# Local attention layers: scores moved to the end of TensorE's step, v's third matmul behind the turned outputs

## The chip, the cores and the metric

The kernel runs on one core of one Trainium2 chip. The metric is the device time of one execution in microseconds (us); the kernel before took 5188.2 us (median of 3 runs, 5182.22 to 5189.37). The core's engines each work through a queue of their own: TensorE (PE, with its weight loads as PEld), ScalarE (ACT), VectorE (DVE), GpSimd (POOL) and SyncE (SP, which issues most DMAs). They meet at semaphores.

## The reference

Four blocks run one after the other on x of 16 sequences x 256 tokens x 128 channels, each followed by a residual sum and a layer norm: attention with relative positions, the local layers, causal attention, and a mixture of experts. The change is in the local layers: six layers, each a local attention with 16 heads of 64 and windows of 32 tokens, and a gated feed-forward.

```python
def local_attention(q, k, v):                  # windows of 32 queries, 64 keys
    sim = jnp.einsum('bhwie,bhwje->bhwij', bq, bk2) * QK_SCALE
    sim = jnp.where(mask, -jnp.finfo(sim.dtype).max, sim)
    attn = jax.nn.softmax(sim, -1)
    return jnp.einsum('bhwij,bhwje->bhwie', attn, bv2)

def attn_layer(x, Wqkv, qs, ksc, Wo):
    q, k, v = jnp.split(x @ Wqkv, 3, -1)
    q, k = l2norm(q) * qs, l2norm(k) * ksc     # by head, then rotated by position
    return local_attention(q, k, v) @ Wo

for i in range(6):
    x = attn_layer(shift_tokens(x), ...) + x
    x = ffn_layer(shift_tokens(x), ...) + x    # layer norm, W1, a * gelu(gate), W2
```

## The kernel before, in words

Each local layer takes the 16 sequences one after the other; one sequence through one layer is a pass. A pass has four steps (j = 0 to 3): two halves of the heads, each for two tiles of 128 tokens. The steps are pipelined across each other by hand: in step j, TensorE projects q, k and v of step j+4, turns q and k of step j+2 (transposes), computes scores of step j+2, multiplies the probabilities of step j+1 with the values, and puts the turned outputs of step j through wo. The feed-forward of the sequence before is spread over the same steps: its output in step 0 (line 1607), its normalised rows turned in step 1 (1631), the first gate matmuls, then the last in step 2 (1608, 1622), the first values in step 3 (1610). Step 3 also turns the next x (1617 to 1620).

Each engine has its own `one_pass`, an order written out by hand, and executes it strictly in that order. TensorE's order is in lines 1590 to 1631, ScalarE's in 1757 to 1803, VectorE's in 1931 to 1957, GpSimd's in 1362 to 1385, SyncE's in 1209 to 1232. What the steps of the argument touch:

- TensorE: `project_qk` (1454; first and last matmuls in lines 1447 to 1452), `turn_qk` (1426; 1436), `project_v` (1467), three matmuls into `bank_c`, the third of which releases v's copy, `turn_outputs` (1476; 1482), which waits for q's copy because it writes to the same bank, `turn_probs` (1487; 1496), which waits for k's copy, the exponentials and the mask, `scores` (1501; 1515), `through_wo` (1520; 1534), which writes to `bank_c` and so waits for v's copy, and for the copy of the turned outputs, and before its last matmul for the copy of the turned probabilities, and `outputs` (1538; 1544), the products with the values.
- ScalarE: `exps` (1721; 1724) waits for VectorE's subtraction; then `guess_norms` (1730, 1732), `mask` (1736) written into the banks of the scores, `squares` (1701) of the projections, `turned_qk` (1688, 1690), `values` (1704; 1710), which copies v out of `bank_c`, `turned_outputs` (1719), `turned_probs` (1715). In step 2 it changes to gelu's table (1696), puts the mask behind q's and k's copies, has the gelus (1754) and changes back (1766). In step 1 it copies the feed-forward's normalised and turned rows (1748); in step 3 the next x (1683, 1684).
- VectorE: `rotate` (1859 to 1866) waits for the squares; then `maxima` (1878) and `less_maxima` (1882) of the scores, `floor_squares` (1872), `normalise` (1896, 1898) of the outputs, and `residual` (1889).
- SyncE: `windows` (1184) waits for v's copy and loads the windows of v into `v_win`, which `outputs` reads three steps later; behind these stand the loads of the next x (`fetch_x`) and the shifted x (`shift_x`).

The scores of a step don't wait in their own name where the loop is full (`behind`, line 1506): the waits of `turn_probs`, which comes right before, cover them. Loops over the middle twelve sequences of a layer are hardware loops, the other passes are written out; the code has 95 full passes, one that fills the pipeline and one that empties it.

Of the kernel before, what the change touches and what calls it, by code (L numbers as in the profile page):

```python
# [128 lines left out]
def build_program(nc, T, out):  # L129
    ctx = ExitStack()  # L130
    with ctx:
# [106 lines left out]
        with ExitStack() as st:  # L238
# [9 lines left out]
            values = sb(st, "a_values", [P, LT, 2, VCHAIN])  # L248
# [799 lines left out]
        with ExitStack() as st:  # L1048
# [105 lines left out]
            with nc.Block() as block:  # L1154
# [262 lines left out]
                def _(pe):  # L1417
# [24 lines left out]
                    def by_high(r, s, i, new_layer):  # L1442
                        hg, ts = s % SEQ // 2, slice(s % 2 * P, s % 2 * P + P)
                        if new_layer is not None and s % 2 == 0:

                            pe.wait_ge(w_low, new_layer * 6 + (3 * hg + i + 1))
                        nc.tensor.matmul(r, xT_hi[:, ts], w_hi[:, piece(hg, i)], start=True, stop=False)  # L1447
                        nc.tensor.matmul(r, xT_hi[:, ts], w_lo[:, piece(hg, i)], start=False, stop=False)  # L1448

                    def by_low(r, s, i):  # L1450
                        hg, ts = s % SEQ // 2, slice(s % 2 * P, s % 2 * P + P)
                        return nc.tensor.matmul(r, xT_lo[:, ts], w_hi[:, piece(hg, i)], start=False, stop=True)  # L1452
# [11 lines left out]
                        by_high(bank[0], s, 1, new_layer)  # L1464
                        by_low(bank[0], s, 1).then_inc(qk_full, 1)

                    def project_v(s, m, new_layer):

                        if not isinstance(m, int) or m > 5:
                            pe.wait_ge(x_added, m - 5)  # L1470
                        elif m > 1:
                            pe.wait_ge(v_done, m - 1)
                        by_high(bank_c, s, 2, new_layer)
                        by_low(bank_c, s, 2).then_inc(v_full, 1)

                    def turn_outputs(m, queries):
# [113 lines left out]
                    def one_pass(part, l, b, x_follows=True, ffn=True, output=True, new_layer=None, new_wo=None,  # L1590
                                 new_ffn=None):
                        ok = lambda step: valid(part, step)
                        n = l * B + b
                        f = n - 1
                        for j in SLOTS[part]:
                            m = n * SEQ + j + 1
                            if part == "first" and j == -SEQ:
                                turn_x(0)
                            if ok(j + 4):
                                project_qk(part, n, j + 4, m + 4, ok(j + 3), new_layer)  # L1600
                            if ok(j + 2):
                                turn_qk(j + 2, m + 2)
                            if ok(j + 4):
                                project_v(j + 4, m + 4, new_layer)
                            if j == 0 and output:
                                ffn_output(n - 2)
                            if j == 2 and ffn:
                                first_gates(f, new_ffn)
                            if j == 3 and ffn:
                                first_values(f)  # L1610
                            if ok(j):
                                turn_outputs(m, ok(j + 2))
                            if ok(j + 1):
                                turn_probs(j + 1, m + 1, ok(j + 2))
                            if ok(j + 2):
                                scores(j + 2, m + 2, ok(j) and ok(j + 1))
                            if j % SEQ == SEQ - 1 and x_follows:

                                pe.wait_ge(t_done, m + 4)
                                turn_x(n + (j + 5) // SEQ)  # L1620
                            if j == 2 and ffn:
                                last_gate_and_value(f)
                            if ok(j):
                                through_wo(n, j, m, ok(j + 4), ok(j + 1), new_wo)
                            elif ok(j + 1):
                                windows_loaded(pe, j + 1, n + (j + 1) // SEQ + 1)
                                pe.wait_ge(p_out, m + 1)
                            if ok(j + 1):
                                outputs(j + 1)
                            if j == 1 and ffn:  # L1630
                                turn_xn(f)
# [31 lines left out]
                def _(act):  # L1663
# [53 lines left out]
                    def turned_outputs(m):  # L1717
                        act.wait_ge(oT_full, m)
                        nc.scalar.copy(oT[:, :, :], bank_a.rearrange("p (a i) -> p a i", a=4)).then_inc(oT_out, 1)  # L1719
# [37 lines left out]
                    def one_pass(part, l, b, x_follows=True, ffn=True, last_front=False, new_ffn=None):  # L1757
# [3 lines left out]
                        for j in SLOTS[part]:  # L1761
# [15 lines left out]
                                turned_qk(j + 2, m + 2)  # L1777
                            if ok(j + 2) and gates_follow:
                                mask(j + 2)
                            if ok(j + 4):  # L1780
                                values(part, n, j + 4, m + 4)
                            if j == 2 and new_ffn is not None:
                                act.wait_ge(w1_ld, (new_ffn + 1) * (16 * N_W1))
                            if j == 2 and ffn:
# [1 line left out]
                                gated(f, 1)  # L1786
                            if ok(j):
                                turned_outputs(m)
                            if ok(j + 1):
                                turned_probs(m + 1)  # L1790
                            if last_front and j == 1:
# [982 lines left out]
```

## Time and profile before

| what | value |
|---|---|
| median of 3 runs | 5188.2 us (5182.22 to 5189.37) |
| the profiled execution | 5190.46 us, of which 5188.7 us is the span from first to last instruction |
| TensorE's mean granted clock over the span | 0.974 |
| busy time over the span | PE 4809.2 us (93%), DVE 3830.0 (74%), ACT 3400.6 (66%), POOL 2676.4 (52%) |
| matmuls in the span | 84978 |

The busy share of an engine is a mean over stages: first attention up to about 1135 us, local layers to about 4260 us, then causal attention and the experts. What the local layers are bound by is read in their stretch alone. In an order of time, each line gives an instruction or a run of equal ones: its start, its length, and in brackets how long its engine had been idle before it, and for whom. Matmuls are pipelined: the length of a block contains the time in which its last matmul empties, so what a block takes of TensorE's queue is the distance from its start to the next start.

### The profile page before, as it was taken

The numbers are of one execution on the slowest core, as the hardware profiler recorded it, in microseconds if no ns is written. First come the engines' busy times: TensorE is split into PE (matmuls) and PEld (weight loads), VectorE is DVE, ScalarE is ACT, GpSimd is POOL, SyncE is SP. The second block draws the span as 40 slices with busy tenths as digits, with TensorE's granted clock in tenths as the row PEclk, the third lists the DMA queues.
The fourth block names the chain that finished last, engine by engine and source line by source line (L and its number), as shares of the span: only waits on it lengthen the run. The fifth ranks groups of instructions, "written<-read, shape, count | busy, mean of one in ns | idle before, by whom it ended". The sixth has DMA issues, their size and how long they took to land. (4 is left out here: it accounts for less than half of the span.)

```text
span 5188.7 us, 210326 instructions
## 1 busy us (share of the span) xinstructions
PE 4809.2 (93%) x84978; PEld 3960.3 (76%) x84978; DVE 3830.0 (74%) x7791; ACT 3400.6 (66%) x6983; POOL 2676.4 (52%) x3403
## 2 busy tenths in 40 slices
PE   6999999989999999999999999999999998788879
PEld 4888888877888788878887788878887886455557
DVE  4777777868888788878887788878887886455543
ACT  2333333337778777777777777777787776566664
POOL 1221222227667666766667666766676664222212
PEclk8999999999999999999999999999999999899889
DMA  1000000013222322232223222332222222000000
GB/s 45 8 8 8 8 8 8 8 38 85 69 68 68 90 69 68 69 87 70 68 68 87 70 68 68 74 84 68 68 74 73 67 69 53 1 0 0 0 0 17
DMA packets 422085, 254.09 MB, mean 49 GB/s; under 512 B 201104, under 2 KB 418734, under 8 KB 420799
## 3 DMA queue, kind: packets, MB, share of 16 engines
q1 hardware_dynamic: 415008, 234.97, 18.8%
q10 hardware_dynamic: 6688, 13.45, 0.8%
q8 instruction: 304, 4.98, 0.4%
q14 instruction: 85, 0.70, 0.0%
HBM read 25.08 MB, written 4.25 MB: 6 GB/s over the span
## 5 line engine op out<-in xcount | busy, mean ns | idle before, releaser
L1313 POOL TENSOR_TENSOR b_rot<-b_t 128x1024 f32<-128x1024 f32 x384 | 907.8, 2364 | 251.8 <-DVE b_t L1861 251.5
L1859 DVE TENSOR_TENSOR b_t<-psum,b_cosg 128x1024 f32<-128x1024 f32 x384 | 469.3, 1222 | 437.0 <-ACT b_sq L1701 429.4
L1329 POOL TENSOR_TENSOR b_qk<-b_rot,b_rnorm 128x1024 f32<-128x1024 f32 x384 | 730.8, 1903 | 41.7 <-issue 0.2
L1447 PE MATMUL psum<-b_w_hi,b_xT_parts 128*128 128x512 f32 x1152 | 524.4, 455 | 27.5 <-issue 18.2
L1701 ACT ACTIVATE b_sq<-psum 128x1024 f32<-128x1024 f32 x384 | 391.4, 1019 | 121.9 <-PE psum L1452 119.6
L1866 DVE TENSOR_REDUCE b_ss_floor<-b_sq 128x16 f32<-128x1024 f32 x384 | 463.9, 1208 | 0.0
L1452 PE MATMUL psum<-b_w_hi,b_xT_parts 128*128 128x512 f32 x1152 | 456.8, 397 | 0.0
L1448 PE MATMUL psum<-b_w_lo,b_xT_parts 128*128 128x512 f32 x1152 | 453.4, 394 | 0.2 <-issue 0.2
L1534 PE MATMUL psum<-shared,b_oT 128*128 128x128 f32 x3072 | 425.2, 281 | 0.8 <-ACT b_oT L1719 0.8
L774 ACT ACTIVATE a_probs<-psum,a_nbias 128x256 f32<-128x256 f32 x512 | 195.4, 487 | 347.5 <-DVE a_nbias L864 347.5
L1436 PE MATMUL psum<-ident,b_qk 128*128 128x128 f32 x3072 | 403.7, 274 | 13.9 <-DVE b_o L1898 13.8
L1436 PEld LDWEIGHTS psum<-ident,b_qk 128*128 128x128 f32 x3072 | 357.5, 141 | 75.5 <-DVE b_o L1898 24.8
L475 POOL TENSOR_TENSOR a_k_diag<-a_k_parts,a_head_rows 128x1024 fp32r<-128x1024 f32 x64 | 119.8, 1894 | 570.9 <-PE psum L622 531.6
L1534 PEld LDWEIGHTS psum<-shared,b_oT 128*128 128x128 f32 x3072 | 379.9, 191 | 27.1 <-issue 1.2
L1724 ACT ACTIVATE b_pr<-b_pr 128x512 f32<-128x512 f32 x384 | 241.6, 629 | 208.0 <-DVE b_pr L1882 192.6
L1898 DVE TENSOR_TENSOR b_o<-psum,b_rs 128x256 f32<-128x256 f32 x768 | 325.9, 424 | 26.4
L1544 PE MATMUL psum<-b_v_win,b_prT 64*32 64x65 f32 x24576 | 338.5, 225 | 4.8 <-issue 4.6
L1515 PE MATMUL psum<-b_kT,b_qTs 64*32 64x64 f32 x24576 | 333.5, 224 | 0.0
L1317 POOL TENSOR_TENSOR b_rn_step<-b_ss,b_rn_guess 128x16 f32<-128x16 f32 x384 | 85.0, 221 | 471.9 <-ACT b_rn_guess L1732 471.7
L1561 PE MATMUL psum<-b_xnT,b_w 128*128 128x256 f32 (+1 forms) x1152 | 307.0, 389 | 17.4 <-DVE b_hid L1922 2.9
L1515 PEld LDWEIGHTS psum<-b_kT,b_qTs 64*32 64x32 f32 x24576 | 270.8, 105 | 61.2 <-issue 49.3
L1544 PEld LDWEIGHTS psum<-b_v_win,b_prT 64*32 64x32 f32 x24576 | 273.9, 105 | 53.3 <-issue 6.9
(276 smaller groups left out, 12360.7 us busy)
## 6 DMA issues: line engine op xcount, KB each, us to landing
b_v_win<-b_v SPq DMA_DIRECT2D x2304, 65.0 KB
b_v_win<-b_v SPq DMA_DIRECT2D x1152, 32.5 KB
oa<-XR SPq DMA_DIRECT2D x1024, 2.0 KB
xcur<-X SPq DMA_DIRECT2D x111, 128.0 KB, 4.3
shared<-in_L_ffn_Wqkv_dram ACTq DMA_DIRECT2D x6, 1536.0 KB
b_x_shifted<-X SPq DMA_DIRECT2D x96, 64.0 KB
b_x_shifted<-X SPq DMA_DIRECT2D x96, 63.5 KB
shared<-in_L_ffn_Wo_dram SPq DMA_DIRECT2D x10, 256.0 KB, 3.4
```

What stands on the lines that cost most here:

```text
L1313: nc.gpsimd.tensor_tensor(rot[:, i, :, :], t1[:, i, :, :], t2[:, i, :, :], ALU.add).then_inc(rot_done, 1)
L1329: nc.gpsimd.tensor_tensor(qk[:, i, :, :], rot[:, i, :, :], rnorm[:, i, :, None].broadcast_to((P, 16, BD)), ALU.mult).then_inc(qk_done, 1)
L1436: last = nc.tensor.transpose(r[:, p * P:(p + 1) * P], qk[:, s % 2, a * 8 + 2 * p:a * 8 + 2 * p + 2, :].rearrange("p h d -> p (h d)"), iden ...
L1447: nc.tensor.matmul(r, xT_hi[:, ts], w_hi[:, piece(hg, i)], start=True, stop=False)
L1448: nc.tensor.matmul(r, xT_hi[:, ts], w_lo[:, piece(hg, i)], start=False, stop=False)
L1452: return nc.tensor.matmul(r, xT_lo[:, ts], w_hi[:, piece(hg, i)], start=False, stop=True)
L1515: last = nc.tensor.matmul(bank[3 + j][qs, p * 2 * WIN:(p + 1) * 2 * WIN], qTs[at, p, qs], kT[at, p, keys], start=False, stop=(p == 3), ski ...
L1534: last = nc.tensor.matmul(bank_c[:, 0:D], oT[:, p, :], wo[:, 4 * (s % SEQ // 2) + p, :], start=(p == 0), stop=(p == 3))
L1544: last = nc.tensor.matmul(r[qs, p * (BD + 1):(p + 1) * (BD + 1)], prT[at, p, qs], v_win[at, s % NV, c, p, :], start=(p == 0), stop=(p == 3 ...
L1701: nc.scalar.activation(sq[:, :], psum[:, 0:2, :].rearrange("p a c -> p (a c)"), ACT.Square).then_inc(sq_done, 1)
L1859: nc.vector.tensor_tensor(t14, x4, tab(cosg, slice(0, BD), BD), ALU.mult)
L1866: nc.vector.tensor_reduce(ss_floor[:, t, :, 0], sq[:, :].rearrange("p (h d) -> p h d", d=BD), AX.X, ALU.add).then_inc(ss_done, 1)
```

## The change

TensorE's `project_v` is cut in two: the first two matmuls stay where they were, the third (`project_v_by_low`) moves behind the turned outputs. The scores move from behind the turned probabilities to behind `through_wo`, right ahead of the products with the values; in step 3 the turning of the next x, and in step 2 the last gate matmuls, so come ahead of the scores. On ScalarE v's copy moves from behind q's and k's copies (in step 2 behind the mask) to behind the copy of the turned outputs, in step 2 also behind the two gelus. VectorE's, GpSimd's and SyncE's orders stay.

```diff
@@ TensorE @@
-                    def project_v(s, m, new_layer):
+                    def project_v_by_high(s, m, new_layer):
 
                         if not isinstance(m, int) or m > 5:
                             pe.wait_ge(x_added, m - 5)
                         elif m > 1:
                             pe.wait_ge(v_done, m - 1)
                         by_high(bank_c, s, 2, new_layer)
+
+                    def project_v_by_low(s):
                         by_low(bank_c, s, 2).then_inc(v_full, 1)
@@ TensorE, one_pass @@
                             if ok(j + 4):
-                                project_v(j + 4, m + 4, new_layer)
+                                project_v_by_high(j + 4, m + 4, new_layer)
                             if j == 0 and output:
                                 ffn_output(n - 2)
...
                             if ok(j):
                                 turn_outputs(m, ok(j + 2))
+                            if ok(j + 4):
+                                project_v_by_low(j + 4)
                             if ok(j + 1):
                                 turn_probs(j + 1, m + 1, ok(j + 2))
-                            if ok(j + 2):
-                                scores(j + 2, m + 2, ok(j) and ok(j + 1))
                             if j % SEQ == SEQ - 1 and x_follows:
 
                                 pe.wait_ge(t_done, m + 4)
...
                             elif ok(j + 1):
                                 windows_loaded(pe, j + 1, n + (j + 1) // SEQ + 1)
                                 pe.wait_ge(p_out, m + 1)
+                            if ok(j + 2):
+                                scores(j + 2, m + 2, ok(j) and ok(j + 1))
                             if ok(j + 1):
                                 outputs(j + 1)
@@ ScalarE, one_pass @@
                                 mask(j + 2)
-                            if ok(j + 4):
-                                values(part, n, j + 4, m + 4)
                             if j == 2 and new_ffn is not None:
                                 act.wait_ge(w1_ld, (new_ffn + 1) * (16 * N_W1))
                             if j == 2 and ffn:
...
                                 gated(f, 1)
                             if ok(j):
                                 turned_outputs(m)
+                            if ok(j + 4):
+                                values(part, n, j + 4, m + 4)
                             if ok(j + 1):
                                 turned_probs(m + 1)
```

## Rows read from the trace of the kernel before

**Rows 1.** Windows: PE, PEld, DVE, ACT, POOL busy us, clock, DMA; stage, two stretches.

```profile
1160.00:4200.00 3040.00, 2921.06 (x60954) 2435.03 (x60957) 2448.99 (x5253) 2372.32 (x4647) 2134.79 (x2767) 1.00 0.29 73
2862.00:2868.50 6.50, 4.20 (x146) 3.53 (x146) 4.02 (x10) 2.69 (x6) 3.13 (x6) 1.00 0.21 57
2868.50:2875.30 6.80, 6.14 (x19) 4.66 (x18) 4.61 (x12) 5.32 (x11) 6.04 (x8) 0.50 0.35 88
```

**Rows 2.** Groups by line, 1160 to 4200 us: busy, mean ns | idle before.

```profile
L1701 ACT ACTIVATE b_sq<-psum 128x1024 f32<-128x1024 f32 x363 | 369.9, 1019 | 111.9 <-PE psum L1452 109.7
```

**Rows 3.** TensorE in order of time, one pass: start, length, line, tiles [idle].

```profile
1407.38 0.49 PE L1447 MATMUL psum<-b_w_hi,b_xT_parts 128*128 128x512 f32 x1 [0.25 <-issue]
...
1409.65 0.47 PE L1447 MATMUL psum<-b_w_hi,b_xT_parts 128*128 128x512 f32 x1
...
1410.43 1.50 PE L1584 MATMUL psum<-b_w,b_hid 128*128 128x128 f32 x12
1411.77 0.60 PE L1482 MATMUL psum<-ident,b_o 128*128 128x128 f32 x4
1412.21 0.60 PE L1496 MATMUL psum<-ident,b_pr 128*128 128x128 f32 x4
1412.74 0.86 PE L1515 MATMUL psum<-b_kT,b_qTs 64*32 64x64 f32 x64
1413.53 1.16 PE L1534 MATMUL psum<-shared,b_oT 128*128 128x128 f32 x8
...
1421.68 0.86 PE L1544 MATMUL psum<-b_v_win,b_prT 64*32 64x65 f32 x64
...
1427.35 0.66 PE L1482 MATMUL psum<-ident,b_o 128*128 128x128 f32 x4 [0.61 <-ACT b_qTs L1688]
...
1429.58 1.09 PE L1561 MATMUL psum<-b_xnT,b_w 128*85 128x256 f32 x4
1430.51 1.05 PE L1534 MATMUL psum<-shared,b_oT 128*128 128x128 f32 x8
1431.49 0.86 PE L1544 MATMUL psum<-b_v_win,b_prT 64*32 64x65 f32 x64
...
1440.55 0.49 PE L1447 MATMUL psum<-b_w_hi,b_xT_parts 128*128 128x512 f32 x1 [0.25 <-issue]
```

**Rows 4.** ScalarE in order of time, the same pass.

```profile
1423.42 0.62 ACT L1724 ACTIVATE b_pr<-b_pr 128x512 f32<-128x512 f32 x1
...
1425.81 1.00 ACT L1701 ACTIVATE b_sq<-psum 128x1024 f32<-128x1024 f32 x1
...
1428.66 0.87 ACT L1754 ACTIVATE b_gel<-psum,b_b 128x256 f32<-128x256 f32 x2
1429.38 0.62 ACT L1719 COPY b_oT<-psum 128x512 f32<-128x512 f32 x1
...
1432.49 0.63 ACT L1724 ACTIVATE b_pr<-b_pr 128x512 f32<-128x512 f32 x1
...
1433.98 1.02 ACT L1701 ACTIVATE b_sq<-psum 128x1024 f32<-128x1024 f32 x1
1434.90 0.58 ACT L1688 COPY b_qTs<-psum 128x512 f32<-128x512 f32 x1
...
1435.84 0.62 ACT L1710 COPY b_v<-psum 128x512 f32<-128x512 f32 x1
```

**Rows 5.** VectorE in order of time, the same pass, step 3 and after.

```profile
1435.04 1.22 DVE L1859 TENSOR_TENSOR b_t<-psum,b_cosg 128x1024 f32<-128x1024 f32 x1 [0.78 <-ACT b_sq L1701]
...
1436.78 0.68 DVE L1861 TENSOR_TENSOR b_t<-psum,b_sing 128x512 f32<-128x512 f32 x1
...
1438.50 0.68 DVE L1878 TENSOR_REDUCE b_m_own<-psum 128x8 f32<-128x512 f32 x1
1439.21 0.69 DVE L1882 TENSOR_TENSOR b_pr<-psum,b_m_own 128x512 f32<-128x512 f32 x1
...
1441.09 0.42 DVE L1898 TENSOR_TENSOR b_o<-psum,b_rs 128x256 f32<-128x256 f32 x1
```

## The prediction

> **What bounds the kernel now.** I read the busy times by stage first, then the groups of instructions by line, then one regular pass of the local layers in order of time on TensorE, ScalarE and VectorE. In the stage of the local layers TensorE is busy for 2921 of 3040 us at the full granted clock (2.4 GHz); no other engine passes 2450 us [rows 1]. So TensorE's own queue sets the pace. A pass (four steps, one sequence through one layer) runs from one first projection to the next, 1407.38 to 1440.55: 33.17 us [rows 3]. The stage holds 363 squares, one a step, so its mean pass is 3040 / 363 x 4 = 33.50 us [rows 1, 2]: passes are almost all alike, and 0.33 us of a mean pass are stalls of a few irregular ones. There are 95 full loop passes in the code (2 + 5 x 16 + 13); only these are counted.
>
> ScalarE and VectorE have idle time in each step, but they stand in a ring with TensorE. ScalarE works strictly in its written order: exponentials (which wait for VectorE's subtraction), norms, mask, squares, the copies of q, k, v, of the turned outputs and of the turned probabilities. In the kernel before the scores leave TensorE ahead of the product with wo and the product with values, so VectorE's maxima and subtraction run beside these: the maxima start at 1438.50, and the products with values only 0.86 + 0.25 us (their length and the end of the loop) ahead of 1440.55, at 1439.44 [rows 3, 5]. The change takes this lead away. The question is how long the ring becomes.
>
> **The change part by part.** Let S be the start of the exponentials in a step. All durations are of the regular pass.
>
> The plain ring, which every step has. Squares start at S+1.49 (1432.49 to 1433.98), q's copy 0.92 later, and it lasts 0.58: q is out at S+2.99 [rows 4]. TensorE's turning of the outputs waits for that. A hop from ScalarE to TensorE takes 0.05 (gelu's end 1428.66 + 0.87 = 1429.53, matmul 1429.58) [rows 3, 4], and the four transposes last 0.66 after a wait (1427.35) [rows 3]: S+3.70. A hop of 0.04 (squares' end 1435.00, rotation 1435.04) [rows 4, 5] brings the copy of the turned outputs to S+3.74. **Here the change moves v's copy behind it**: it starts a spacing of two copies later (1434.90 to 1435.84 is 0.94 for two, so 0.47) and lasts 0.62 [rows 4]: v is out at S+4.83. The product with wo waits for it, since both use one bank: S+4.88. It takes 0.98 (1430.51 to 1431.49) [rows 3], and **only then come the scores**, at S+5.86. From their start to the next exponentials: 0.86 for the scores [rows 3], a hop of 0.03 to 0.04, maxima to subtraction 0.71, subtraction 0.69 [rows 5], a hop of 0.04, in all 2.33. The next S is at 8.20. Nothing in this ring can run ahead: each member waits for the one before it, or stands behind it in its engine's order.
>
> Step 0 has the output of the feed-forward in front of the turned outputs, so TensorE itself is late. Its projection starts at S - 2.33 + 0.79 (scores to next block) + 0.86 + 0.25 (values, and the end of the loop, shown as idle at 1407.38) = S - 0.43. From there to the turned outputs are 4.39 us (1407.38 to 1411.77), less the third of v's matmuls that moves, 0.78 / 3 = 0.26 (1409.65 to 1410.43) [rows 3]: S+3.70 in place of S+3.04, and 0.60 in place of 0.66 for the turning. Step 0: 8.20 + 0.66 - 0.06 = 8.80.
>
> Step 1 ends with the feed-forward's normalised rows: they are turned behind the products with values, and their copy stands on ScalarE ahead of the exponentials, which so follow the start of these products by 1.74 (1421.68 to 1423.42) [rows 3, 4]. Products at S+5.86+0.79, so the next S is at 6.65 + 1.74 = 8.39.
>
> Step 2 has gelu's table load and two gelus. From S = 1423.42: squares at +2.39, gelus at +5.24, copy of the turned outputs at +5.96 [rows 4]. v's copy no longer stands between mask and gelus, so these two come 0.47 earlier: 4.77 (done 5.64) and 5.49. v is out at 5.49 + 0.47 + 0.62 = 6.58. TensorE's last gate matmuls follow the gelus at 5.69 and take 0.93 (1429.58 to 1430.51) [rows 3], to 6.62. So wo at 6.63, scores at 7.61, next S at 9.94. The table load back stands between the last gelu and the next exponentials and fits in this wait.
>
> Step 3 turns the next x, and this waits for VectorE's rotation: squares end at S+1.49+1.02, the rotation starts 0.04 later and its third product ends 2.42 after its start (1435.04 to 1436.78 + 0.68) [rows 4, 5]: S+4.97. Before, the turning came behind the scores; now TensorE arrives earlier and waits. Four transposes at 0.44 (1411.77 to 1412.21) [rows 3] put wo at 5.46 in place of 4.88. Step 3: 8.20 + 0.58 = 8.78.
>
> Pass after: 8.80 + 8.39 + 9.94 + 8.78 = 35.91 us, **2.74 more** than 33.17; over 95 passes 260 us. The irregular stalls (0.33 x 95 = 31 us) lie in part on TensorE alone, which now has slack; I let half go: 16 us. Sum +244 us.
>
> What the move gives TensorE. Scores and products with values use the same small tiles. The product with wo lasts 1.16 behind the scores and 1.05 behind full-size matmuls, and turned probabilities take 0.53 to the next start ahead of scores where turned outputs take 0.44 ahead of other transposes [rows 3]: 0.20 us a step less. The third of v's matmuls alone between transposes is not in the trace: between 0.26 (a third of v's block) and 0.35 (that and one more change of 0.09); I take 0.35, since it stands between transposes, which leaves 0.11. In my sum this is worth nothing: TensorE then waits for v's copy. The Trainium skill speaks for the change here: "TensorEngine Tiling (Array Packing)", section Tiling Modes, says that a change of tiling mode drains the engine. The trace agrees that a change costs something, at the 0.09 to 0.11 us of the two places above.
>
> What hides the rest. v's third matmul ends some 0.2 us before v's copy could start in any case; if it came later, each 0.1 us adds 38 us. VectorE's order is kept, so the normalisation of the outputs now stands behind maxima and subtraction of scores that come late. Its last product ends at most 2.30 us after the subtraction's start (1439.21 to 1441.09 + 0.42) [rows 5], at S+1.57. TensorE needs it for k's turnings, 0.44 us ahead of v's block, which is 2.27 behind the projection's start (1407.38 to 1409.65) [rows 3]: at S+1.40 in step 0, S+1.15 in the others (no loop end). So k's turnings can wait 0 to 0.4 us. In step 1 this is paid out of TensorE's wait for q's copy (it could turn outputs at S - 0.68 + 2.79 = S+2.11, q is out at 2.99); in step 0 there is no such cover, and it costs up to 0.17 x 95 = 16 us, which I put in the range. GpSimd's chain and SyncE's queue are moved past nothing: SyncE's window loads wait for v's copy, which comes about 1 us later in its step (step 3: S+4.83 in place of 1435.84 + 0.62 - 1432.49 = 3.97 [rows 4]), and behind them stand the loads of x and of shifted x; the windows are used three steps later, over 24 us, so I count nothing.
>
> **The rivals.** (a) *The chain*, as above: 5190.5 (profiled execution, of a span of 5188.7) + 244 = 5434; the median before is 2.3 lower, so 5432. With hops 0.02 shorter or longer (5 a step) it moves by 38 us, with none or all of the irregular stalls, or with the late k in step 0, by 16 each: 5380 to 5490.
>
> (b) *TensorE stays the bound and the change is faster.* If ScalarE's and VectorE's idle time absorbs the later scores, each step is shorter by the 0.11 us above: 0.11 x 4 x 95 = 42 us, 5146. For it: TensorE is 96% busy and both others below 81% [rows 1]. It decides when the ring is under TensorE's step, a mean of 8.29; the plain ring alone is 8.20, but all four extras would then have to vanish. Against it: step 2's ring is 9.94 with table load, gelus and two copies in one order. The page's rule named above gives this result too.
>
> (c) *Part of the ring is hidden*: the extras of steps 0, 1 and 3 (0.60, 0.19, 0.58) don't add to it: 1.37 x 95 = 130 less; 5302. Against it: the waits behind them are written out.
>
> (d) *The granted clock falls.* In one irregular pass TensorE was busy for 4.20 of 6.50 us (2862 to 2868.5), and the next 6.8 us ran at half (1.2 GHz) [rows 1]. After the change TensorE waits in each pass, at most about 1 us at one place. One such fall doubles the 2.8 us from projection to turned outputs, about 1 us of which is slack: 1.9 us; in every second pass 90 us more, 5522. Against it: waits of this size stand in the trace (0.61 at 1427.35 [rows 3]) and the stage is at full clock.
>
> **How the numbers follow.** (a) 0.80, (b) 0.05, (c) 0.05, (d) 0.08, no change 0.02 (a tie of gain and ring). A measurement of this kernel tells about 0.2% from no change. Faster 0.05, same 0.02, slower 0.93. The range takes in (a), and most of (d) and of what lies between (a) and (c): 5350 to 5520.
>
> **What would show it.** Right: ScalarE's exponentials wait for the subtraction in steps 0, 2 and 3, about 3.0, 1.2 and 1.9 us each; VectorE's maxima wait for the scores in nearly all steps, 400 to 500 us (now next to nothing); the product with wo waits for v's copy in steps 0 and 1 (about 0.6 each); the turning of x waits for the rotation; TensorE's busy share of the stage falls to 88 to 90%; steps of 8.8, 8.4, 9.9, 8.8. Wrong: TensorE still back to back; maxima that don't wait; half-clock stretches in the stage (then (d)).

## The result and the profile after

The kernel after takes 5483.55 us (median of 4 runs, 5480.52 to 5492.9) against 5187.62 (5182.22 to 5189.37): 1.0575 times the time before, with a 95% interval of 1.0557 to 1.0594. The forecast was 5432 us, with a range of 5350 to 5520: slower, as forecast, by 296 us in place of 244. The profiled span grew by 295.1 us, from 5188.7 to 5483.8.

The page of the kernel after, first the busy times, then five groups of instructions (busy time, mean ns of one | idle time of the engine before them, and what ended it):

```profile
PE 4840.5 (88%) x84978; PEld 3927.4 (72%) x84978; DVE 3842.8 (70%) x7791; ACT 3381.7 (62%) x6983; POOL 2675.1 (49%) x3403
...
L1728 ACT ACTIVATE b_pr<-b_pr 128x512 f32<-128x512 f32 x384 | 241.7, 629 | 605.2 <-DVE b_pr L1886 605.2
L1882 DVE TENSOR_REDUCE b_m_own<-psum 128x8 f32<-128x512 f32 x384 | 265.4, 691 | 479.7 <-PE psum L1517 479.7
...
L1536 PE MATMUL psum<-shared,b_oT 128*128 128x128 f32 x3072 | 436.1, 285 | 96.0 <-ACT b_v L1714 94.5
...
L1536 PEld LDWEIGHTS psum<-shared,b_oT 128*128 128x128 f32 x3072 | 373.0, 191 | 171.7 <-ACT b_v L1714 162.4
...
L1546 PE MATMUL psum<-b_v_win,b_prT 64*32 64x65 f32 x24576 | 380.7, 228 | 41.2 <-issue 41.1
```

TensorE's work is the same (84978 matmuls), but now it waits. The first four groups are one ring: the exponentials (L1728) wait for the subtraction (L1886), whose maxima (L1882) wait for the scores (L1517), which stand behind the product with wo (L1536), which waits for v's copy (L1714). The last, 41 us ahead of the products with values that end with "issue", belongs to no ring; it comes up again below.

The stage of the local layers, 1160 to 4200 us, answers to [rows 1]:

```profile
1160.00:4200.00 3040.00, 2696.46 (x55819) 2196.92 (x55820) 2254.53 (x4817) 2158.68 (x4260) 1960.08 (x2541) 0.99 0.27 67
```

TensorE is busy for 2696 of 3040 us, 88.7%. No engine is near its limit any more; what bounds the stage is a chain of waits. One regular pass on TensorE in order of time (start, length, line, tiles, [idle before]) answers to [rows 3]:

```profile
1401.22 0.49 PE L1447 MATMUL psum<-b_w_hi,b_xT_parts 128*128 128x512 f32 x1 [0.28 <-issue]
...
1405.38 0.60 PE L1484 MATMUL psum<-ident,b_o 128*128 128x128 f32 x4
1405.73 0.48 PE L1452 MATMUL psum<-b_w_hi,b_xT_parts 128*128 128x512 f32 x1
1406.05 0.60 PE L1498 MATMUL psum<-ident,b_pr 128*128 128x128 f32 x4
1407.14 1.16 PE L1536 MATMUL psum<-shared,b_oT 128*128 128x128 f32 x8 [0.49 <-ACT b_v L1714]
1408.23 0.80 PE L1517 MATMUL psum<-b_kT,b_qTs 64*32 64x64 f32 x60
...
1409.78 0.50 PE L1447 MATMUL psum<-b_w_hi,b_xT_parts 128*128 128x512 f32 x1
...
1422.78 0.66 PE L1484 MATMUL psum<-ident,b_o 128*128 128x128 f32 x4 [0.81 <-ACT b_qTs L1692]
...
1424.53 1.09 PE L1563 MATMUL psum<-b_xnT,b_w 128*85 128x256 f32 x4 [0.42 <-ACT b_gel L1758]
1425.49 1.16 PE L1536 MATMUL psum<-shared,b_oT 128*128 128x128 f32 x8
1426.58 0.80 PE L1517 MATMUL psum<-b_kT,b_qTs 64*32 64x64 f32 x60
...
1433.93 0.65 PE L1422 MATMUL psum<-ident,b_x_parts 128*128 128x128 f32 x4 [0.70 <-DVE b_t L1865]
1434.42 1.06 PE L1536 MATMUL psum<-shared,b_oT 128*128 128x128 f32 x8
...
1437.24 0.49 PE L1447 MATMUL psum<-b_w_hi,b_xT_parts 128*128 128x512 f32 x1 [0.25 <-issue]
```

The pass lasts 1437.24 - 1401.22 = 36.02 us, 2.85 more than the 33.17 before. v's third matmul (L1452) alone between two transposes takes 0.32 to the next start (1405.73 to 1406.05). ScalarE in the same pass, its exponentials and the copies of v, answers to [rows 4]:

```profile
1401.69 0.64 ACT L1728 ACTIVATE b_pr<-b_pr 128x512 f32<-128x512 f32 x1 [1.96 <-DVE b_pr L1886]
...
1406.50 0.59 ACT L1714 COPY b_v<-psum 128x512 f32<-128x512 f32 x1
...
1410.58 0.64 ACT L1728 ACTIVATE b_pr<-b_pr 128x512 f32<-128x512 f32 x1 [3.00 <-DVE b_pr L1886]
...
1418.86 0.62 ACT L1728 ACTIVATE b_pr<-b_pr 128x512 f32<-128x512 f32 x1
...
1424.81 0.63 ACT L1714 COPY b_v<-psum 128x512 f32<-128x512 f32 x1
...
1428.93 0.63 ACT L1728 ACTIVATE b_pr<-b_pr 128x512 f32<-128x512 f32 x1 [1.36 <-DVE b_pr L1886]
...
1433.08 0.59 ACT L1714 COPY b_v<-psum 128x512 f32<-128x512 f32 x1
...
1437.75 0.63 ACT L1728 ACTIVATE b_pr<-b_pr 128x512 f32<-128x512 f32 x1 [1.96 <-DVE b_pr L1886]
```

From one exponentials to the next: 8.89, 8.28, 10.07, 8.82 us in steps 0 to 3. These distances, as medians over the passes from 1300 to 4200 us, are called the steps below (8.86, 8.29, 10.07, 8.82 for the kernel after).

**Where the 295 us are.** From the first projection of the local layers to the end of their last products with values are 3235.2 us before and 3522.9 after, 287.6 more, of which 95 x 2.85 = 271 are the longer regular pass. What lies outside rose by 7, from 1953.4 to 1960.9; in the thirteen kernels of this case it lies between 1952.3 and 1962.9, and it is 1953.7 in `scores_alone` and 1960.2 in `v_split_alone` (both below), so it doesn't follow the scores' place. So 271 us are the regular pass (forecast: 260), 17 are irregular (forecast: -16), and 7 lie outside.

**The irregular part.** Of the 95 full passes 72 run in hardware loops, the other 23 are written out. In written-out passes, and in first turns of the six hardware loops, TensorE now stalls in the middle of the products with values. TensorE in order of time, in a written-out pass and in a loop's first turn, and the DMA queues from 1194 to 1197.3 us (packets, MB, share of 16 engines):

```profile
1194.66 0.46 PE L1546 MATMUL psum<-b_v_win,b_prT 64*32 64x65 f32 x24
1197.33 0.64 PE L1546 MATMUL psum<-b_v_win,b_prT 64*32 64x65 f32 x38 [2.20 <-issue]
...
1280.00 0.59 PE L1546 MATMUL psum<-b_v_win,b_prT 64*32 64x65 f32 x36
1282.43 0.44 PE L1546 MATMUL psum<-b_v_win,b_prT 64*32 64x65 f32 x26 [1.84 <-issue]
```

```profile
q1 hardware_dynamic: 225, 0.18, 22.9%
q8 instruction: 1, 0.02, 2.8%
```

It waits for no semaphore there, and the code has no wait between these matmuls. What ends the stall is the landing of a packet of instructions. That queue moves 16 KB packets (4.98 MB in 304 on the page); the one in this window runs from 1194.54 to 1196.03, and TensorE goes on 1.3 us later. Counted as distances of over 0.35 us from one weight load to the next inside scores and products, before has 10 such stalls (7.4 us in all) and after 27 (47.0 us): 21 in written-out passes (36.3 us) and 6 in first turns of loops (10.7 us), none in a later turn. Over all thirteen kernels of this case these are 245, 173 in written-out passes and 72 in first turns, and every one ends 1.19 to 1.62 us after the landing of an instruction packet. In the passes of the kernel after that are of these two kinds, a packet comes about every 7 us, and only 6% of the time lies at that distance behind a landing, so chance doesn't do this. A loop's first turn loads its code as written-out code is loaded: 35 packets start in the six first turns, 2 in the 66 later ones. In a regular pass of a hardware loop, 1402 to 1438 us, the DMA queues show no instruction packet at all, and no stall. So where the expectations below call the stalls those of written-out passes alone, they leave out the loops' first turns.

### The profile page after: what moved, and what is told of

It reads as the page before. It is cut to its first block and busy times, and to the rows that moved or that the text cites. A ratio compares the mean times of both kernels' runs of the same rounds, so it can differ in the third digit from the quotient of the medians.

```text
span 5483.8 us, 210326 instructions
## 1 busy us (share of the span) xinstructions
PE 4840.5 (88%) x84978; PEld 3927.4 (72%) x84978; DVE 3842.8 (70%) x7791; ACT 3381.7 (62%) x6983; POOL 2675.1 (49%) x3403
## 3 DMA queue, kind: packets, MB, share of 16 engines
q8 instruction: 304, 4.98, 0.4%
## 5 line engine op out<-in xcount | busy, mean ns | idle before, releaser
L1728 ACT ACTIVATE b_pr<-b_pr 128x512 f32<-128x512 f32 x384 | 241.7, 629 | 605.2 <-DVE b_pr L1886 605.2
L1882 DVE TENSOR_REDUCE b_m_own<-psum 128x8 f32<-128x512 f32 x384 | 265.4, 691 | 479.7 <-PE psum L1517 479.7
L1447 PE MATMUL psum<-b_w_hi,b_xT_parts 128*128 128x512 f32 x1152 | 528.0, 458 | 31.2 <-issue 21.1
L1536 PE MATMUL psum<-shared,b_oT 128*128 128x128 f32 x3072 | 436.1, 285 | 96.0 <-ACT b_v L1714 94.5
L1536 PEld LDWEIGHTS psum<-shared,b_oT 128*128 128x128 f32 x3072 | 373.0, 191 | 171.7 <-ACT b_v L1714 162.4
L1452 PE MATMUL psum<-b_w_hi,b_xT_parts 128*128 128x512 f32 x1152 | 491.0, 426 | 0.8 <-issue 0.8
L1436 PE MATMUL psum<-ident,b_qk 128*128 128x128 f32 x3072 | 436.6, 282 | 25.0 <-DVE b_o L1902 24.6
L1436 PEld LDWEIGHTS psum<-ident,b_qk 128*128 128x128 f32 x3072 | 344.1, 142 | 147.1 <-DVE b_o L1902 93.0
L1546 PE MATMUL psum<-b_v_win,b_prT 64*32 64x65 f32 x24576 | 380.7, 228 | 41.2 <-issue 41.1
L1546 PEld LDWEIGHTS psum<-b_v_win,b_prT 64*32 64x32 f32 x24576 | 313.7, 105 | 45.1 <-issue 44.2
L1484 PE MATMUL psum<-ident,b_o 128*128 128x128 f32 x1536 | 241.8, 280 | 102.6 <-ACT b_qTs L1692 102.5
```

Of the source, the lines that this page charges most:

```text
L1436: last = nc.tensor.transpose(r[:, p * P:(p + 1) * P], qk[:, s % 2, a * 8 + 2 * p:a * 8 + 2 * p + 2, :].rearrange("p h d -> p (h d)"), iden ...
L1536: last = nc.tensor.matmul(bank_c[:, 0:D], oT[:, p, :], wo[:, 4 * (s % SEQ // 2) + p, :], start=(p == 0), stop=(p == 3))
L1546: last = nc.tensor.matmul(r[qs, p * (BD + 1):(p + 1) * (BD + 1)], prT[at, p, qs], v_win[at, s % NV, c, p, :], start=(p == 0), stop=(p == 3 ...
```

## The experiments

The theory: the ring of the prediction, with v's copy, wo and scores in it. The rivals: v's move alone does it; TensorE's own extras; the clock. Regular passes are read from projection to projection, as the sum of the medians of the four steps (33.15 before, 36.05 after; the medians of whole passes are 33.22 and 36.06, 2.84 apart).

**One half each.** In `v_split_alone` the scores go back behind the turned probabilities; `scores_alone` is the kernel before with only the scores moved.

```diff
 v_split_alone, against after
                                 turn_probs(j + 1, m + 1, ok(j + 2))
+                            if ok(j + 2):
+                                scores(j + 2, m + 2, ok(j) and ok(j + 1))
 scores_alone, against before
                                 pe.wait_ge(p_out, m + 1)
+                            if ok(j + 2):
+                                scores(j + 2, m + 2, ok(j) and ok(j + 1))
                             if ok(j + 1):
                                 outputs(j + 1)
```

> The kernel after, with the scores put back behind the turned probabilities; v's third matmul and v's copy stay behind the turned outputs. Theory (the ring through the late scores is the cost): scores leave early again, v's copy ends before TensorE is through with turned outputs, v's third matmul, turned probabilities and scores (2.1 us, the two copies need 1.8), so the product with wo hardly waits for it; what is left is a matmul alone between transposes, up to 0.1 us a step where TensorE has no other wait: 5190 to 5230 us. Rival (v's late copy is the main cost): most of the loss stays, about 5400 us, with long waits of the product with wo for v's copy.

> The kernel before, with the scores alone moved ahead of the products with values; v's three matmuls and v's copy stay where they were. Theory (ring): wo waits only for the copy of the turned outputs, 0.49 us earlier in the plain ring; step 0 gains 0.2 (TensorE has v's third matmul in front again), step 1 gains 0.5, step 2 loses 0.46 (v's copy in front of the gelus), step 3 stays, set by the rotation: 0.2 to 0.3 us a pass less than after, about 5460 us (5430 to 5480). Rival (v's late copy is the main cost): near before, 5200 to 5260 us.

`v_split_alone` took 5218.07 us, 1.004 (1.0027 to 1.0052) times before, with a regular pass of 33.31. `scores_alone` took 5521.71, 1.0631 (1.0607 to 1.0656), with 36.15. So the scores' place makes nearly all of the loss, and that v's copy is the main part falls. Yet `scores_alone` missed its range (5430 to 5480): its step 2 is 0.54 longer than that of after (10.52 against 9.98, projection to projection), near the 0.46 expected, since v's copy stands between mask and gelus again. But step 1 is only 0.28 shorter where 0.5 was expected, and the clock falls. TensorE in order of time in one of its regular passes, and windows of it (us, busy PE, PEld, DVE, ACT, POOL, granted clock, DMA share, GB/s):

```profile
1457.21 0.66 PE L1482 MATMUL psum<-ident,b_o 128*128 128x128 f32 x4 [0.58 <-ACT b_qTs L1688]
1457.71 0.81 PE L1496 MATMUL psum<-ident,b_pr 128*128 128x128 f32 x4
1459.45 1.83 PE L1561 MATMUL psum<-b_xnT,b_w 128*85 128x256 f32 x4 [0.92 <-ACT b_gel L1754]
```

```profile
1452.00:1459.70 7.70, 6.20 (x66) 4.70 (x53) 5.43 (x12) 6.82 (x14) 5.80 (x9) 1.00 0.21 52
1459.70:1463.10 3.40, 3.40 (x28) 2.67 (x34) 0.56 (x1) 2.41 (x4) 1.86 (x1) 0.50 0.33 81
```

Two waits, 0.58 and 0.92 us, and then 3.4 us at half the clock; the last gate matmuls take 1.83 where they took 1.09 in [rows 3]. The local layers have 31 such stretches, 25 of them behind these two waits, in passes of every kind. After waits 0.81 and 0.42 in the same places and stays at full clock there; it has 9 stretches, one while the pipeline fills and 8 behind a stall of 1.7 to 2.2 us for instructions, in written-out passes and first turns. So rival (d) is real, but it is v's move that keeps it away from the change.

**A member of the ring taken out.** ScalarE's mask goes behind q's and k's copies in every step, which takes it out of the way from the exponentials to q's copy; once in the kernel after, once in the kernel before as a control.

```diff
-                            if ok(j + 2) and not gates_follow:
-                                mask(j + 2)
...
-                            if ok(j + 2) and gates_follow:
+                            if ok(j + 2):
                                 mask(j + 2)
```

> The kernel after, with ScalarE's mask copy behind q's and k's copies in every step, as step 2 has it. TensorE's work and order are unchanged. Theory (ring): the mask's 0.59 us leave the way from the exponentials to the squares and to q's copy: steps 1 and 3 (whose turning of x waits for the rotation) shorter by 0.4 to 0.6 each, step 0 (TensorE late itself) and step 2 about unchanged: 0.85 to 1.1 us a pass, 80 to 105 us less than after, 5380 to 5405 us. Rival (TensorE's own queue is still what counts, with dearer switches): no change, 5484 us.

> The kernel before, with ScalarE's mask copy behind q's and k's copies in every step. Control of the run after with the same edit. Theory: before, TensorE's queue is the bound and the ring has slack; q's copy comes earlier, which TensorE waits for only in step 1 (0.19 us), the mask later, which turned probabilities wait for: within 20 us of before, 5170 to 5210 us. Rival (the mask's place is worth 0.5 us a step by itself): 5100 us or less.

`after_mask_late` took 5457.6 us, 1.0504 (1.0482 to 1.0527); the control 5212.9, 1.0031 (1.002 to 1.0042). Where TensorE bounds, the mask's late place costs some 17 us against the runs of before taken with it; where the ring does, it brings 26 us (37 by the ratios). That is far less than the 80 to 105 expected. Step 3 got 0.39 shorter and step 1 0.16, but steps 0 and 2 stayed: in step 0 TensorE itself is late, in step 2 the mask was already behind. In step 1 two things take the mask's gain: k's turnings wait 0.28 for VectorE's normalisation, which TensorE's wait for q's copy no longer covers, and the mask itself, moved only behind k's copy, still stands ahead of the copies of the turned outputs and of v, which follow it without a wait (starts 1411.47, 1411.99, 1412.47 in one pass). So the edit moves the mask within the ring more than it takes it out. The regular pass, 36.05 to 35.46, makes 56 us, and the stalls for instructions ate a part (61.3 us, from 47.0).

**A member added.** A second copy of the turned outputs into a tile that nothing reads, ahead of the copy, in after and in before.

```diff
                         act.wait_ge(oT_full, m)
+                        nc.scalar.copy(spare[:, :, :], bank_a.rearrange("p (a i) -> p a i", a=4))
                         nc.scalar.copy(oT[:, :, :], bank_a.rearrange("p (a i) -> p a i", a=4)).then_inc(oT_out, 1)
```

> The kernel after, with one more ScalarE copy (the turned outputs, into a tile that nothing reads) ahead of the copy of the turned outputs: ScalarE's queue is 0.47 us longer at that place in every step, nothing else changes. Theory (ring): v's copy and with it wo, scores, maxima and exponentials come 0.47 later in steps 0 and 1, 0.43 in step 2 (behind the last gates), and not at all in step 3, where the product with wo waits for the next x anyway: 1.37 us a pass, 130 us, 5610 us (5585 to 5630). Rival (TensorE is the bound, with dearer switches): ScalarE has 2 to 3 us of idle time a step, no change, 5484 us.

> The kernel before with the same extra copy, the control. Theory: the scores are out already, the turned probabilities' copy has 0.6 to 0.7 us before wo's last matmul waits for it; at most 0.25 us in one step a pass gets through: 5187 to 5210 us. Rival (the copy costs its 0.47 us a step in this kernel too): about 5360 us.

After: 5648.89 us, 1.0876 (1.0858 to 1.0895). Before: 5229.39, 1.0064 (1.0046 to 1.0082). ScalarE of `after_copy_twice` in order of time, step 0:

```profile
1410.49 0.59 ACT L1724 COPY b_spare<-psum 128x512 f32<-128x512 f32 x1 [0.78 <-PE psum L1485]
1410.97 0.59 ACT L1725 COPY b_oT<-psum 128x512 f32<-128x512 f32 x1
1411.45 0.60 ACT L1715 COPY b_v<-psum 128x512 f32<-128x512 f32 x1
```

One more copy moves the next by 0.48, and the steps grow by 0.46, 0.49, 0.49 and 0.01: a copy ahead of v's goes straight into the ring, except in step 3, where the turning of x waits longer anyway. That is 1.45 x 95 = 138 us, and 15 more of stalls, of the 165 measured (130 expected; 5648.89 lies above the range of 5585 to 5630). In before the same copy costs 33 us in all, where at most about 20 were expected: it lengthens step 2 by 0.26 and step 1 by 0.16, so the copies' way was not all free there either.

**The turning of x behind the scores.** In step 3 the scores wait behind a turning that waits for the rotation. Does it help to let them pass?

```diff
                             if ok(j + 2):
                                 scores(j + 2, m + 2, ok(j) and ok(j + 1))
+                            if j % SEQ == SEQ - 1 and x_follows:
+
+                                pe.wait_ge(t_done, m + 4)
+                                turn_x(n + (j + 5) // SEQ)
                             if ok(j + 1):
                                 outputs(j + 1)
```

> The kernel after, with the turning of the next x in step 3 behind the scores, as before had it. It takes the wait for VectorE's rotation out of the ring of step 3 (0.58 us in the forecast). Theory: TensorE's wait at the turning of x goes, wo and scores come 0.5 us earlier in step 3, but ScalarE's two copies of the next x now end some 0.3 us after the subtraction and hold the exponentials, and the values come 0.5 us later, which step 0 sees: step 3 shorter by 0.1 to 0.3 us, step 0 longer by 0.1 to 0.2: 5460 to 5490 us. Rival (the wait for the rotation is what step 3 costs, all of it): 55 us less, 5430 us.

No: 5528.76 us, 1.0641 (1.0623 to 1.0659). Step 3 got 0.26 shorter, as expected, but step 0 grew by 0.61 where 0.1 to 0.2 was expected. ScalarE and TensorE at the end of step 3, in order of time:

```profile
1436.94 0.58 ACT L1687 CAST b_xT_parts<-psum 64x512 fp32r<-64x512 f32 x1 [2.13 <-PE psum L1422]
1437.53 0.58 ACT L1688 CAST b_xT_parts<-psum 64x510 fp32r<-64x510 f32 x1
1438.13 0.63 ACT L1728 ACTIVATE b_pr<-b_pr 128x512 f32<-128x512 f32 x1
```

```profile
1438.24 0.49 PE L1447 MATMUL psum<-b_w_hi,b_xT_parts 128*128 128x512 f32 x1 [0.55 <-ACT b_xT_parts L1688]
```

The wait moved on: ScalarE's casts of the next x now come late, ahead of the exponentials in its order, and the next projection waits for them.

**Loops and written-out passes apart.** v is moved everywhere; the scores are late only in the 72 passes of the hardware loops, or only in the 23 others.

```diff
 late_in_loops
-                            if ok(j + 2):
+                            if ok(j + 2) and isinstance(b, int):
                                 scores(j + 2, m + 2, ok(j) and ok(j + 1))
...
+                            if ok(j + 2) and not isinstance(b, int):
+                                scores(j + 2, m + 2, ok(j) and ok(j + 1))
 late_written_out: the two conditions exchanged
```

> v's third matmul and v's copy moved as in the kernel after, in all passes; the scores late only in the hardware loops (72 of the 95 passes), and early, as before, in the 23 passes written out. Theory (ring in every pass, 36.05 - 33.31 = 2.74 us each over v_split_alone; the stalls inside the products with values come from late scores in written-out passes): 5187 + 21 (v split alone) + 72 x 2.74 = 5405 us (5390 to 5425), stalls no more than before (at most 12, under 10 us). Rival (the stalls belong to the written-out passes whatever the scores' place, and something slower elsewhere set them off): over 20 stalls stay, 5440 us.

> The complement: scores late only in the 23 passes written out, early in the hardware loops. Theory: 5187 + 21 + 23 x 2.74 = 5271 us from the ring, and 25 to 40 us from some 25 stalls: 5296 to 5311 us. Rival (stalls cost nothing, they fall into the ring's waits): 5271 us; rival (no stalls): 5271 us and under 12 of them.

`late_in_loops`: 5401.6 us, 1.0402 (1.0385 to 1.042), that is 212 more than before, where 72 x 2.85 = 205. `late_written_out`: 5288.37, 1.0183 (1.0166 to 1.02), that is 99 more, where 23 x 2.85 = 66: the other 33 us are mostly irregular (v's move makes the loops' passes some 0.1 us longer), and the time is 8 us under the range expected. The products with values on the pages of the two:

```profile
L1546 PE MATMUL psum<-b_v_win,b_prT 64*32 64x65 f32 x24576 | 367.6, 227 | 12.5 <-issue 12.3
```

```profile
L1546 PE MATMUL psum<-b_v_win,b_prT 64*32 64x65 f32 x24576 | 352.8, 226 | 41.3 <-issue 41.3
```

12.3 us of stalls in the first, 41.3 in the second (41.1 in after). Counted by weight loads as above, `late_in_loops` has 10 stalls, 15.1 us where under 10 were expected: 12.1 of these are in the loops' first turns, whose scores are late. `late_written_out` has 24, 46.4 us, 23 of them in written-out passes. So the stalls belong to the scores' late place wherever code is loaded.

**A pause ahead of the products.** In written-out passes alone, 4 or 9 extra matmuls into a bank that is free there, between scores and products.

```diff
+                    def gap(m):
+
+                        pe.wait_ge(t_done, m)
+                        for _ in range(4):
+                            nc.tensor.matmul(bank[1][:, 0:P], ident[:, :], ident[:, :], start=True, stop=True)
...
                                 scores(j + 2, m + 2, ok(j) and ok(j + 1))
+                            if isinstance(b, int) and ok(j + 1) and ok(j + 2) and ok(j + 4):
+                                gap(m + 4)
                             if ok(j + 1):
                                 outputs(j + 1)
```

> The kernel after, with four more matmuls (128x128, 8 records, about 1 us, into a bank whose content has been used) between scores and products with values, in the passes written out alone (about 24 of 95); the hardware loops are as in after. The question is the 27 stalls of 1 to 2.5 us (47 us) inside the products with values, all in written-out passes. Theory (256 tile instructions in a row outrun TensorE's supply of instructions): with a pause between the two blocks, as the product with wo gave it before, at most 10 stalls of under 10 us in all are left; the time moves little, since the pause itself costs 1 to 2 us in each of these passes: 5460 to 5510 us. Rival (late loads or another wait of these passes): the stalls stay, over 20 of them, and the time is 5510 us or more.

> after_gap with nine matmuls in the pause in place of four, some 1.9 us in place of 0.9. after_gap left as many stalls as after (27), but 29.6 us in place of 47.0. Theory (what the products wait for comes at a time of its own, and a pause in front eats into the stall): 0.9 us more of pause takes most of the rest, under 12 us in all and fewer than 15. Rival (a stall of its own length per written-out step, whatever stands in front): near 30 us again.

`after_gap`: 5541.9 us, 1.066 (1.0642 to 1.0678); 27 stalls as in after, but 29.6 us of them in place of 47.0. By its signs (over 20 stalls, over 5510 us) the rival came, not the theory. `after_gap_double`: 5634.9 us (one run); 8 stalls, 14.1 us (expected: under 15, under 12). All 8 are in first turns of loops, where no pause stands; the written-out passes, which have it, are left without a stall (in `after_gap` they have 22, 20.7 us). From the pages, TensorE and the instruction queue, first of the one, then of the other:

```profile
PE 4928.2 (89%) x85722; PEld 4017.6 (72%) x85722; DVE 3850.0 (69%) x7791; ACT 3387.2 (61%) x6983; POOL 2674.9 (48%) x3403
...
q8 instruction: 310, 5.08, 0.4%
```

```profile
PE 5028.1 (89%) x86652; PEld 4120.5 (73%) x86652; DVE 3851.7 (68%) x7791; ACT 3385.0 (60%) x6983; POOL 2675.4 (47%) x3403
...
q8 instruction: 317, 5.19, 0.4%
```

A pause eats the stall without shortening the whole, so what the products wait for comes at its own time. Neither expectation named it; the queue does. Only TensorE's code grew: 744 recorded matmuls more brought 6 more packets than the 304 of after, 1674 brought 13, that is 132 and 127 bytes for a matmul with its weight load (a packet more or less would change this by 22 and 10). Scores and products are 128 recorded matmuls, so about 16 KB: one packet. After executes this in the 1.55 us from 1408.23 to 1409.78; a transfer takes about 1.1 us, and 1.2 to 1.6 more until TensorE goes on. In the kernel before the product with wo, 8 matmuls in 1.08 us (1413.53 to 1414.61, in the pass of [rows 3]), stood between the two and would have given the fetch time. That stalls end with a landing is shown; that they grew because the two blocks became neighbours is shown by `late_written_out` and by the longer pause, which takes them away where it stands; the supply's depth isn't read here.

## Why the prediction was right or wrong

**The ring was right.** Forecast steps: 8.80, 8.39, 9.94, 8.78, in all 35.91; measured: 8.89, 8.28, 10.07, 8.82, in all 36.06. The members also stand where they were put (S is the start of a step's exponentials). In step 2 (S = 1418.86) v was to be out at S+6.58 and wo to start at S+6.63: v's copy ends at 1425.44, S+6.58, and wo starts at 1425.49, S+6.63. In step 0 (S = 1401.69) the turned outputs were to come at S+3.70: 1405.38 is S+3.69. In step 3 (S = 1428.93) the turning of x was to make wo start at S+5.46: it starts at S+5.49. Step 1's exponentials come, as worked out, behind the normalised rows, and wait for no subtraction.

**The signs**, with the waits of the kernel after from 1200 to 4500 us (us in total, times, longest):

```profile
ACT b_pr L1728 <- DVE b_pr L1886: 563.0, 271, 4.0
DVE b_m_own L1882 <- PE psum L1517: 448.0, 358, 2.3
...
PE psum L1536 <- ACT b_v L1714: 89.0, 180, 0.5
PE psum L1422 <- DVE b_t L1865: 57.6, 88, 0.7
...
PE psum L1436 <- DVE b_o L1902: 21.1, 82, 0.3
```

The exponentials were to wait 3.0, 1.2 and 1.9 us in steps 0, 2 and 3: 3.00, 1.36, 1.96. The maxima were to wait 400 to 500 us: 448. wo was to wait about 0.6 for v's copy in steps 0 and 1: 0.49 each, 180 times, about twice a pass. x's turning waits for the rotation (0.70). The busy share was to be 88 to 90%: 88.7%. The turnings of q and k wait 0.26 in one step of most passes (the last line), within the 0 to 0.4 put down; it is step 1, where TensorE then still waits 0.27 for q's copy, so it is covered, and the 16 us that the range held for it were not paid.

**What the move gives.** The kernel before, in the pass of [rows 3]:

```profile
1414.61 0.94 PE L1544 MATMUL psum<-b_v_win,b_prT 64*32 64x65 f32 x64
1415.49 0.50 PE L1447 MATMUL psum<-b_w_hi,b_xT_parts 128*128 128x512 f32 x1
```

Tile changes were to save TensorE 0.20 us a step, and v's third matmul to cost 0.35. It costs 0.32. Scores and products as neighbours take 1.55 us to the next block in step 0 where before 0.79 [rows 3] and 0.88 (1414.61 to 1415.49 in the same pass) made 1.67. This agrees with the rule of the Trainium skill ("TensorEngine Tiling (Array Packing)", section Tiling Modes) that a change of mode drains the engine, at about 0.12 us for two changes fewer. The prediction counted this as worth nothing; it does arrive in step 1, whose exponentials follow the products: the scores' start to the next exponentials takes 2.43 there (1416.43 to 1418.86) in place of 0.79 + 1.74 = 2.53. But of the product with wo I had it wrong: I took its 1.16 for the price of following the scores, and its 1.05 in my ring, since it would follow full-size matmuls. It follows these now, and in step 2 still takes 1.16 and 1.09 to the next start (1425.49 to 1426.58), where the same neighbours gave 1.05 and 0.98 before [rows 3]. In step 3, where v's copy is out 0.75 us ahead (1433.08 + 0.59, against 1434.42), it takes 1.06. What fits is that its weight loads wait for v's copy too (162.4 us on the page) and so don't run ahead; no run tests this alone. So 0.98 in the sum should have been 1.09 in steps 0 to 2, 0.33 us a pass. That the ring came out only 0.15 short, 11 us over the run (271 against 260), is in part luck: step 1 came out 0.11 shorter than forecast in spite of this, by the 0.10 above and since its squares start at S+1.40 (1410.58 to 1411.98) in place of S+1.49.

**The step that failed** is the one on irregular stalls: "The irregular stalls (0.33 x 95 = 31 us) lie in part on TensorE alone, which now has slack; I let half go: 16 us." In the 93 passes behind the first one (30.17 us before, 37.97 after), the time above the median pass went from 31 to 42 us; the rest of the 17 is in the first pass, the filling and the emptying. Before, 22 of the 31 were in the first turns of the hardware loops and 9 in written-out passes. The first turns fell to 12, so there nearly half went, as the step has it; but the written-out passes rose to 31 (the later turns have about nothing in both). What came are stalls of the products with values, 27 of 47.0 us in place of 10 of 7.4, with 8 stretches at half clock behind stalls of this kind. I had read the irregular passes only as a stock that could shrink, and had looked at a regular pass of a loop alone, where no code is loaded. The move puts two of TensorE's longest blocks by instructions next to each other, and where code is loaded they outrun the loading. Of the 52 us that the forecast was short, 33 are this term (-16 forecast, +17 measured), 11 the regular pass and 7 the rest of the program. The range held all this, but the irregular term had the wrong sign.

**The rivals.** (b), TensorE stays the bound, falls: of its 0.11 us a step only step 1 gets anything, and its own condition, all four extras gone, was not near. (c), part of the ring hidden, falls: `after_copy_twice` shows a copy's full 0.48 us in three of four steps, and step 3's cover is a wait that was in the sum. (d), the clock, did not decide here, but was nearer than its 0.08 says: the kernel with the scores alone has it in 25 of its passes, after waits of 0.58 and 0.92 us in one step, where the change has 0.81 and 0.42.

## What to carry to other kernels

An engine at 96% is not safe from the others' idle time: where three engines work strictly in order and hand one item round, add up the way once around, from a start to its own next start, and compare it with the busiest engine's step; a block that gives others a lead must not be put behind a block that waits for them. Read where a moved block's weight loads can start as well as the block, and price it by a place where they wait. And look at written-out code and at a hardware loop's first turn apart from its later turns: there instructions have to be loaded, and in this kernel a row of many small matmuls was where it stalled.

## What the runs showed of the hardware that was not expected

- TensorE stalls for its instructions where code is loaded: 245 stalls in thirteen kernels, each ending 1.19 to 1.62 us after a 16 KB packet of instructions landed, and up to 2.7 us long; 173 in written-out passes, 72 in the first turns of hardware loops, none in a later turn. A recorded matmul with its weight load is about 130 bytes of it.
- Short waits close together can cost half the clock for 3.4 us: 0.58 and 0.92 us in one step did in 25 passes of `scores_alone`, 0.81 and 0.42 in the same step of the kernel after did not in a regular pass.
